# Moving the addition of the transposed row maxima from VectorE to TensorE and ScalarE

### Which function is being tuned?

```python
h = concatenate([tokens(x), txt], axis=1)          # (64, 193, 128)
h = h + block(layernorm(h))                        # the block is below
h = h + gate * (layernorm(h) @ W_sel + b_sel)      # one expert of 16 per image

def block(x):
    h1 = ln(mamba(x) + x)
    q, k, v = heads(h1 @ mha_in_w.T + mha_in_b)    # 8 heads of 16
    s = einsum('bhqd,bhkd->bhqk', q, k) / sqrt(16)
    o = einsum('bhqk,bhkd->bhqd', softmax(s, axis=-1), v)
    h2 = ln(o @ mha_out_w.T + mha_out_b + h1)
    return ln(gelu(h2 @ w1.T + b1) @ w2.T + b2 + h2)
```

### Which lines change?

The product that transposes the row maxima now first puts q itself into the PSUM bank with an identity product and then accumulates the transposed maxima on it; for that the transposes become plain matmuls with the identity. ScalarE copies the sum back over q, where VectorE added before. The step `A qaug` thus moves from VectorE to ScalarE and needs no table load there. The order of all steps, on all engines, is laid anew.

```diff
@@ -73,34 +73,34 @@
 
 
 ORDER = (
-    ("F bc 1", 2), ("K x", 1), ("E out", 5), ("F hstore", 1), ("K txt", 0), ("E hres", 4), ("C bc 2", 2),
-    ("E store", 5), ("C bc 3", 2), ("F bcst", 1), ("F bc 0", 1), ("A o0", 3), ("E wsel", 4), ("A mt1", 3),
-    ("E gbm", 4), ("A st10", 3), ("K mm0", 0), ("K mm1", 0), ("E y2", 4), ("A st11", 3), ("C sum 6", 2), ("K mm2", 0),
-    ("C sum 7", 2), ("C drv 1", 1), ("A pv1", 3), ("C g", 2), ("K pos", 0), ("C scan 0", 1), ("B sel1", 3),
-    ("F mean", 0), ("C out", 2), ("C drv 2", 1), ("A var", 2), ("B o1", 3), ("C hc 0", 1), ("B ao", 3),
-    ("C scan 1", 1), ("F var", 0), ("E2 sq", 3), ("C skip", 1), ("F rstd", 0), ("E2 var", 3), ("C sum 0", 1),
-    ("F x0", 0), ("C dec 3", 1), ("C scan 2", 1), ("E2 rstd", 3), ("F in_u", 0), ("A rstd", 2), ("C hc 1", 1),
-    ("C dec 4", 1), ("A nrm", 2), ("C sum 1", 1), ("C drv 3", 1), ("F u", 0), ("F in_z", 0), ("E2 nrm", 3),
-    ("C hc 2", 1), ("F zs", 0), ("E f1a", 3), ("C scan 3", 1), ("A qk", 2), ("E ga", 3), ("C drv 4", 1),
-    ("A qk_ev", 2), ("A v", 2), ("C drv 5", 1), ("E f1b", 3), ("A v_ev", 2), ("E gb", 3), ("A s00", 2), ("C hc 3", 1),
-    ("E f2", 3), ("A max00", 2), ("C dec 5", 1), ("C scan 4", 1), ("A s01", 2), ("E3 sq", 3), ("C sum 2", 1),
-    ("A max01", 2), ("C dec 6", 1), ("E3 var", 3), ("C drv 6", 1), ("A mt0", 2), ("E3 rstd", 3), ("F xp", 0),
-    ("A qaug0", 2), ("E3 nrm", 3), ("A st00", 2), ("C hc 4", 1), ("F xd", 0), ("C sum 3", 1), ("A pr00", 2),
-    ("E hh", 3), ("C scan 5", 1), ("A st01", 2), ("F dt", 0), ("A pr01", 2), ("F sp_v", 0), ("C scan 6", 1),
-    ("A pv0", 2), ("F sp_e", 0), ("E4 mean", 3), ("E4 sq", 3), ("A o_ev0", 2), ("E4 var", 3), ("F poly0", 0),
-    ("C hc 5", 1), ("A sel0", 2), ("E4 rstd", 3), ("F sp_q", 0), ("E4 xm", 3), ("C drv 7", 1), ("A rd0", 2),
-    ("A s10", 2), ("F sp_l", 0), ("C sum 4", 1), ("E msum", 3), ("A max10", 2), ("C dec 7", 1), ("F poly1", 0),
-    ("E lg", 3), ("A s11", 2), ("E top", 3), ("C sum 5", 1), ("A max11", 2), ("E lge", 3), ("E gate", 3),
-    ("F dtl", 0), ("A qaug1", 2), ("E gbc", 3), ("F dts", 0), ("C hc 6", 1), ("A pr10", 2), ("E gbias", 3),
-    ("C scan 7", 1), ("A pr11", 2), ("F dtu", 0), ("C dec 0", 0), ("C hc 7", 1), ("C drv 0", 0), ("C dec 1", 0),
-    ("E outa", 3), ("B o_ev1", 2), ("B rd1", 2), ("A sq", 1), ("F sq", -1), ("C dec 2", 0),
+    ("E out", 5), ("E2 nrm", 4), ("C hc 1", 2), ("C scan 2", 2), ("A qk", 3), ("C scan 3", 2), ("E f1a", 4),
+    ("C sum 1", 2), ("C hc 2", 2), ("A v", 3), ("E f1b", 4), ("C drv 4", 2), ("A s00", 3), ("C hc 3", 2), ("E f2", 4),
+    ("A max00", 3), ("C drv 5", 2), ("C sum 2", 2), ("C scan 4", 2), ("E3 var", 4), ("A s01", 3), ("E3 rstd", 4),
+    ("F xp", 1), ("A max01", 3), ("F xd", 1), ("E3 nrm", 4), ("C dec 6", 2), ("F bcst", 1), ("K txt", 0), ("E hh", 4),
+    ("F dt", 1), ("C hc 4", 2), ("E hres", 3), ("A mt0", 3), ("F sp_v", 1), ("C scan 5", 2), ("A qaug0", 3),
+    ("E4 mean", 4), ("F sp_e", 1), ("A st00", 3), ("E4 sq", 4), ("A pr00", 3), ("E4 var", 4), ("C drv 6", 2),
+    ("E4 rstd", 4), ("A st01", 3), ("C sum 3", 2), ("F poly0", 1), ("A pr01", 3), ("E4 xm", 4), ("C scan 6", 2),
+    ("C dec 7", 2), ("A pv0", 3), ("A o_ev0", 3), ("E msum", 4), ("C hc 5", 2), ("E lg", 4), ("A sel0", 3),
+    ("A rd0", 3), ("E top", 4), ("F bc 0", 1), ("A s10", 3), ("F sp_q", 1), ("C sum 4", 2), ("A max10", 3),
+    ("E wsel", 4), ("E lge", 4), ("F sp_l", 1), ("F poly1", 1), ("A s11", 3), ("E gate", 4), ("F dtl", 1),
+    ("C sum 5", 2), ("A max11", 3), ("A o0", 3), ("C hc 6", 2), ("E gbm", 4), ("A mt1", 3), ("K mm0", 0),
+    ("E gbc", 4), ("C drv 7", 2), ("A qaug1", 3), ("K mm1", 0), ("F dts", 1), ("C scan 7", 2), ("E y2", 4),
+    ("K mm2", 0), ("A st10", 3), ("C sum 6", 2), ("F dtu", 1), ("A pr10", 3), ("E gbias", 4), ("C hc 7", 2),
+    ("C dec 0", 1), ("A st11", 3), ("C drv 0", 1), ("F bc 1", 1), ("K x", 0), ("C sum 7", 2), ("A pr11", 3),
+    ("C drv 1", 1), ("E outa", 4), ("A pv1", 3), ("K pos", 0), ("C g", 2), ("F mean", 0), ("C scan 0", 1),
+    ("B o_ev1", 3), ("F sq", 0), ("B sel1", 3), ("F var", 0), ("B rd1", 3), ("C out", 2), ("C dec 1", 1),
+    ("C drv 2", 1), ("A sq", 2), ("B o1", 3), ("F rstd", 0), ("A var", 2), ("C hc 0", 1), ("B ao", 3), ("A rstd", 2),
+    ("F x0", 0), ("C skip", 1), ("E2 sq", 3), ("C scan 1", 1), ("E2 var", 3), ("F in_u", 0), ("E2 rstd", 3),
+    ("C dec 2", 1), ("C drv 3", 1), ("C dec 3", 1), ("A nrm", 2), ("C sum 0", 1), ("F u", 0), ("F in_z", 0),
+    ("C bc 2", 1), ("F hstore", 0), ("F zs", 0), ("A qk_ev", 2), ("E ga", 3), ("A v_ev", 2), ("E gb", 3),
+    ("C dec 4", 1), ("C bc 3", 1), ("E store", 4), ("E3 sq", 3), ("C dec 5", 1),
 )
 LAG = {"K": -1, "F": 0, "C": 1, "A": 2, "B": 3, "E": 3}
 LAGS = tuple(lag for _, lag in ORDER)
 A_OR_B = "AB"
 IN_GELU = ("E ga", "E gb")
 IN_SILU = ("F u", "F zs")
-NO_TABLE = ("F sq", "F sp_q", "F xd", "F sp_v", "A sq", "A qk_ev", "A v_ev", "A o_ev0", "B o_ev1", "E2 sq",
+NO_TABLE = ("F sq", "F sp_q", "F xd", "F sp_v", "A sq", "A qk_ev", "A v_ev", "A qaug0", "A qaug1", "A o_ev0", "B o_ev1", "E2 sq",
             "E3 sq", "E4 sq", "E outa")
 
 
@@ -480,6 +480,13 @@
                              ACT.Copy)
                 last.then_inc(s["v_done"], 1)
 
+            def q_augment(b):
+                def f(a, _):
+                    act.wait_ge(s["mt_mm"], PAIR * a + b + 1)
+                    A(qT[:, :, b * T:b * T + T], ap[:, 0, 0:W].rearrange("p (e k) -> p e k", e=GRP), ACT.Copy
+                      ).then_inc(s["qaug_done"], 1)
+                return f
+
             def probs(b, t):
                 n = KTILES[t][1]
 
@@ -561,6 +568,7 @@
                  "E4 sq": square(4, sq4, fe[:, 0, 0:W], "ln4_mean", e3_c, "ln4_out"), "E4 rstd": invert(4, sq4, fe[:, 1, 0:W]),
                  "E lge": expert, "E outa": gated_out}
                 | {f"C dec {c}": decay(c) for c in range(NCH)}
+                | {f"A qaug{b}": q_augment(b) for b in range(PAIR)}
                 | {f"A pr{b}{t}": probs(b, t) for b in range(PAIR) for t in range(2)}
                 | {f"{A_OR_B[b]} o_ev{b}": o_evac(b) for b in range(PAIR)}
                 | {f"{A_OR_B[b]} rd{b}": inv_sum(b) for b in range(PAIR)}))
@@ -715,10 +723,12 @@
 
                 def f(a, _):
                     pe.wait_ge(s["max_done"], 4 * a + 2 * b + 2)
+                    mm(ap[:, 0, 0:W].rearrange("p (e k) -> p e k", e=GRP), ident_s[:, :], qT[:, :, b * T:b * T + T],
+                       True, False)
                     for e in range(GRP):
                         for t, (k0, n) in enumerate(KTILES):
-                            last = pe.transpose(ap[:, 0, e * T + k0:e * T + k0 + n],
-                                                negm[0:n, t, e, :, :].rearrange(flat), ident_s[0:n, 0:n])
+                            last = mm(ap[:, 0, e * T + k0:e * T + k0 + n], negm[0:n, t, e, :, :].rearrange(flat),
+                                      ident_s[0:n, 0:n], False, e == GRP - 1 and t == 1)
                     last.then_inc(s["mt_mm"], 1)
                 return f
 
@@ -998,14 +1008,6 @@
                                     AX.X, ALU.max, negate=True).then_inc(s["max_done"], 1)
                 return f
 
-            def q_augment(b):
-                def f(a, _):
-                    V.wait_ge(s["mt_mm"], PAIR * a + b + 1)
-                    q = qT[:, :, b * T:b * T + T]
-                    V.tensor_tensor(q, q, ap[:, 0, 0:W].rearrange("p (e k) -> p e k", e=GRP),
-                                    ALU.add).then_inc(s["qaug_done"], 1)
-                return f
-
             def o_second(a, _):
                 V.wait_ge(s["rd_done"], PAIR * a + PAIR)
                 V.tensor_tensor(oT[:, :, 1, :], o_sb[:, :, :], rden[:, :, :], ALU.mult).then_inc(s["o1_done"], 1)
@@ -1086,7 +1088,7 @@
                  "E top": top, "E gate": gate_out, "E gbc": gate_copy, "E gbias": gate_bias}
                 | {f"C drv {c}": drive(c) for c in ON_DVE} | {f"C scan {c}": scan(c) for c in range(NCH)} | {f"C hc {c}": times_c(c) for c in range(NCH)}
                 | {f"A max{b}{t}": maxima(b, t) for b in range(PAIR) for t in range(2)}
-                | {f"A qaug{b}": q_augment(b) for b in range(PAIR)} | {"B o1": o_second})
+                | {"B o1": o_second})
 
 
 # ---- launch: the host only lays the data out ----
```

### What did one profiled run look like?

One profiled execution on the slowest core, in us unless ns is written; L12 is line 12 of the kernel. 1 busy time (PEld: TensorE's weight loads), 2 busy tenths in 40 slices (PEclk: granted clock), 3 DMA queues, 4 the chain that ended last, 5 costly groups with the idle time before them and its releaser, 6 DMA issues.

```text
span 2635.4 us, 34766 instructions
## 1 busy us (share of the span) xinstructions
PE 2331.3 (88%) x13210; PEld 1374.3 (52%) x13210; DVE 2403.1 (91%) x2155; ACT 1649.4 (63%) x2758; POOL 122.0 (5%) x164
## 2 busy tenths in 40 slices
PE   5789999999999999999999999999999999999775
PEld 3445555555555555555555555555555555555442
DVE  2999999999999999999999999999999999999931
ACT  2456666666766666676666676666666666666532
POOL 0000000000000000000000000000000000000000
PEclk9899999999999999999999999999999999999986
DMA  4323333232332332333323233332223333322200
GB/s 148 123 82 124 105 128 105 102 124 84 127 105 104 115 116 102 106 118 113 105 102 124 84 127 105 128 105 102 110 98 117 114 105 111 120 99 87 83 9 10
DMA packets 69113, 274.98 MB, mean 104 GB/s; under 512 B 8539, under 2 KB 30948, under 8 KB 65252
## 3 DMA queue, kind: packets, MB, share of 16 engines
q1 hardware_dynamic: 66900, 268.55, 28.8%
q0 software_dynamic: 2048, 4.23, 0.6%
HBM read 258.52 MB, written 14.23 MB: 103 GB/s over the span
## 4 chain that ended last, share of the span: by engine, by line
DVE 49%; PE 33%; issue 9%; ACT 8%; DMA 0%; SPq 0%; DVEq 0%; POOLq 0%; POOL 0%; ACTq 0%
DVE hst L962 20%; PE yp L572 13%; PE fe L572 12%; PE ap L572 8%; DVE hst L974 8%; DVE hst L947 7%; DVE negm L996 5%; DVE cen L829 3%; ACT dec L462 2%; ACT pT L489 2%; DVE dtu L829 2%; ACT sq L395 1%; DVE x L829 1%; ACT sq L388 1%; ACT dtu L441 1%
## 5 line engine op out<-in xcount | busy, mean ns | idle before, releaser
L962 DVE TENSOR_TENSOR_SCAN hst<-dec,hst 128x1544 f32<-128x1544 f32 x256 | 858.8, 3365 | 0.0
L572 PE MATMUL yp<-hst,ident_s 128*128 128x386 f32 x2048 | 759.0, 515 | 11.5 <-DVE hst L974 11.5
L462 ACT ACTIVATE dec<-dt,a_neg 128x384 f32<-128x384 f32 x1024 | 541.6, 604 | 92.8 <-DVE hst L962 88.7
L572 PEld LDWEIGHTS yp<-hst,ident_s 128*128 128x128 f32 x2048 | 390.2, 198 | 301.6 <-issue 75.2
L974 DVE TENSOR_TENSOR hst<-hst,bc_rep 128x1544 f32<-128x1544 f32 x256 | 449.8, 1757 | 0.0
L947 DVE TENSOR_TENSOR hst<-dtu,bc_rep 128x1544 f32<-128x1544 f32 x256 | 443.9, 1755 | 2.2 <-PE yp L572 1.5
L489 ACT ACTIVATE pT<-ap 128x1544 f32<-128x1544 f32 (+1 forms) x128 | 186.2, 1455 | 317.5 <-PE ap L572 316.8
L996 DVE TENSOR_REDUCE negm<-ap 128x8 f32<-128x1544 f32 (+1 forms) x128 | 224.0, 1750 | 17.7 <-PE ap L572 17.7
L572 PE MATMUL fe<-x,tap_s 128*128 128x386 f32 x512 | 174.9, 495 | 7.3 <-DVE x L829 7.3
L572 PE MATMUL ap<-kT,qT 32*128 32x193 f32 (+1 forms) x2048 | 125.2, 361 | 56.6 <-ACT rden L505 48.9
L572 PEld LDWEIGHTS fe<-x_t,tokw_s 112*128 112x128 f32 x1344 | 161.1, 196 | 17.8 <-issue 9.1
(11 more groups left out here) (146 smaller groups left out, 2846.3 us busy)
## 6 DMA issues: line engine op xcount, KB each, us to landing
bc_rep<-bc_scratch SPq DMA_DIRECT2D x256, 772.0 KB, 5.2
x_t<-in_xh SPq DMA_DIRECT2D x32, 1176.0 KB, 9.2
h_scratch<-h_new SPq DMA_DIRECT2D x32, 193.0 KB, 5.7
h_res<-h_scratch SPq DMA_DIRECT2D x32, 193.0 KB, 2.6
out<-outb SPq DMA_DIRECT2D x32, 193.0 KB, 6.0
wsel<-in_wexp POOLq DMA_DIRECT2D x64, 64.5 KB, 2.1
h_new<-in_txt SPq DMA_DIRECT2D x32, 128.0 KB, 2.5
bc_scratch<-xd SPq DMA_DIRECT2D x32, 48.2 KB, 1.6
```

Of the source, the lines that this page charges most:

```text
L462: last = A(dec[:, slot, j, :, 1:T], src, ACT.Exp, scale=a_neg[:, k:k + 1])
L572: return pe.matmul(out_ps, lhsT, rhs, start=first, stop=last)
L962: V.tensor_tensor_scan(x, dec[:, slot, :, :, :].rearrange("p j b t -> p (j b t)"), x, 0.0, ALU.mult, ALU.add).then_inc(s["scan_done"], 1)
```

### How fast was the old version?

| what | value |
|---|---|
| time, median of 3 runs | 2639.42 us (2634.63 to 2639.96) |
| the profiled execution: its time, its span | 2637.26 us, 2635.4 us |
| VectorE (DVE) busy | 2403.1 us, 91% |
| TensorE (PE) busy, weight loads (PEld) | 2331.3 us, 88%; 1374.3 us, 52% |
| ScalarE (ACT) busy | 1649.4 us, 63% |
| GpSimd (POOL) busy | 122.0 us, 5% |
| chain that ended last, by engine | DVE 49%, PE 33%, issue 9%, ACT 8% |
| mean granted TensorE clock | 0.956 of full speed |

### Did it help?

Slower: a run takes 0.96% more time than it did.

The changed kernel takes 2659.85 us (median of 6 runs, 2658.96 to 2664.72) where the kernel before, on the same chips, takes 2636.99 us (2629.36 to 2639.96): a ratio of 1.0096, 95% interval 1.0079 to 1.0112. It is 23 us slower.

A forecast was written before the change was run, and what follows sets the result against it. The prediction took VectorE as the tightest engine, TensorE close behind: 2639 - 35 = 2604 us if only VectorE's work counted, about a third of the gain lost to TensorE, so 2615 us, range 2588 to 2652 us.

The forecast's parts named there:

- The price on TensorE: Identity product and plain float32 products instead of transposes: about +1.06 us for each of 64 images, +68 us.
- The step that failed: TensorE, idle for 304 us, comes near VectorE's load: about a third of the 35 us gain lost, leaving 24 us.
- The other step that failed: Row-maxima additions on VectorE, busy 2403.1 of 2635.4 us: all 35.1 us lie on the tight engine; alone, 2604 us.
- The strongest way to the other side: TensorE becomes the bound, its 68 us appear as VectorE waits: about 2672 us; chance of slower 0.25.
- The relief through fewer gaps on TensorE: State sums on TensorE: eight instructions took 4.08 us once, 2.76 us elsewhere, so fewer gaps may speed some work.

### Why was the prediction wrong?

The forecast was a gain of 24 us, 2615 us: VectorE is the tightest engine, it loses 35 us of work, and about a third of that is lost because TensorE gets 68 us more. Measured were 2659.85 us, 23 us slower than before. The range up to 2652 us did not hold it.

The main cause: the added identity product and the plain products in place of the transposes hold TensorE about 1.16 us longer per image, and in the changed kernel TensorE sets the time (78% of the chain). The changed kernel without these products (and so without q in the scores) took 2615.57 us, faster than the kernel before, so they cost 44 us, or 48 us with each run set against the kernel before on its own chip. Products of about the same length that feed nothing, issued elsewhere on TensorE, brought the loss back, 2674.85 us.

Point by point:

- The price on TensorE was about right: 1.06 us per image forecast, 1.16 us by the starts of the products. In total that is 74 us instead of 68.
- The step that failed was to let only about a third of VectorE's 35 us, some 12 us, be lost to these 68 us, because TensorE was idle for 304 us. Measured were 44 to 48 us in the new order. In the order of before, the new operations took 2671.79 us where the kernel before took 2640.27 us on the same chip: 32 us lost, with VectorE's work already taken off. The idle time was not the room that it was taken for: 205 us of it (the sum of TensorE's waits for ScalarE) were round trips, a product, ScalarE's work on it, the next product. With the products that sum stayed, 208 us in the order of before; in the new order, where it is smaller, it was 124 us without them and 125 us with them. What the products did fill is waits for VectorE: from 88 to 71 us in the order of before, from 120 to 74 us in the new one.
- In the order of before, the rest of the 74 us went in part to the clock: TensorE's idle time fell only from 304 to 290 us, and the mean granted clock rose from 0.956 to 0.967 of full speed, which is 28 us less of withheld full-speed time (116 us, 2635.4 x 0.044, against 88 us, 2670.3 x 0.033); how much of it TensorE's work felt is not measured.
- The other step that failed was to take VectorE's 91% as a sign that its work counts one for one. In the order of before, ScalarE's copy in place of VectorE's addition, without the added products, gained nothing (2645.11 us, ratio 1.0031 to the kernel before), and with the products on TensorE it made no difference whether VectorE or ScalarE copied the sum (2671.24 and 2671.79 us). A chain that lies on VectorE for 49% and on TensorE for 33% is here that of two engines that are close to each other, and the one that got more work took the chain over, 78%.
- The new order had no term in the sum. Alone, with the old operations, it took 2662.18 us, a loss of 22 us. There the chain lies on VectorE for 59% and on TensorE for 14%, TensorE waits 49.5 us for the addition itself, and taking the addition off VectorE gained 47 us. So the change as made is a sum of three, each against the kernel before on its own chip: the new order costs 22 us with the old operations, the addition taken off VectorE gains 47 us, and the products cost 48 us, 23 us in all. That the 35 us of work were worth 47 us is due to that order and its waits; the forecast did not see it, and the gain hides a part of what the products cost.
- The strongest way to the other side was named rightly, TensorE as the bound, with 2672 us; it was given too small a chance. As it said, part of the loss shows as waits of VectorE: in the new order the products raise its wait for the state sums from 4.2 to 32.9 us and that for a layer norm from 60.4 to 74.1 us. The relief through fewer gaps on TensorE, which the forecast also named, was there in the order of before, as above, but not in the changed kernel: its mean clock is 0.941, near that of the new order with the old operations (0.939) and a little below that without the products (0.945). So the lower clock comes with the order, for the most part.

What stays open: which steps of the new order cost the 22 us (one VectorE instruction got 15 us longer with it, see the last section; no run shows how much of that the time felt), and whether TensorE's round trips to ScalarE are what hides the gain for VectorE in the order of before. The second is read from the waits, and no run took one of these round trips away.

### What carries over to other kernels?

Idle time of an engine is room only if the work that is to fill it can be issued during it: look at who ends each gap, and count gaps that end with the answer to the engine's own last product as part of its load (here these gaps kept their length, and only those that ended with another engine's work shrank). When two engines are near each other, moving work from one to the other pays the difference of two prices and not the price that is removed; test the price that is added by itself first, with products that feed nothing. And an order of steps that was laid for one set of operations is judged with those operations: here the same order lost 22 us with the old ones and, without the added products, allowed a gain of 25 us.

### What was not expected of the hardware?

One VectorE instruction that the change does not touch took 1022 ns before and 1482 ns after on the mean (32 times, 14.7 us in all). In the round shown it runs beside a GpSimd product that is 0.4 us ahead of it; in the kernel before, that GpSimd product ran 8 us ahead of it, at 1342.83 us. First the kernel after, then the kernel before:

```profile
1362.87 1.06 POOL L343 TENSOR_TENSOR oT<-o_sb,rden 128x386 f32<-128x386 f32 x1
...
1363.28 1.47 DVE L839 SCALAR_TENSOR_TENSOR dtu<-sp_l,ln_unit,dtu 128x772 f32<-128x772 f32 x1
```

```profile
1342.83 1.35 POOL L343 TENSOR_TENSOR oT<-o_sb,rden 128x386 f32<-128x386 f32 x1 [56.25 <-ACT rden L507]
...
1351.18 1.02 DVE L829 SCALAR_TENSOR_TENSOR dtu<-sp_l,ln_unit,dtu 128x772 f32<-128x772 f32 x1
```

The new order with the old operations shows it as well (1498 ns), the new operations in the old order do not (1022 ns), so it belongs to the order. The Trainium skill, "SBUF — State Buffer", section Who interferes with whom, says that a VectorE instruction with two SBUF inputs contends with a GpSimd instruction that reads SBUF. The trace agrees: the instruction is 0.45 us longer where the two overlap, and in the changed kernel the three of the 32 that do not overlap took 1.02 us. No run moved the GpSimd product alone, but its start differs from round to round, and the VectorE instruction ended 0.82 to 0.83 us behind the end of the GpSimd product in all 29 overlaps of the changed kernel. The run without TensorE's added products shows the same lag with other starts:

```profile
874.22 1.01 POOL L343 TENSOR_TENSOR oT<-o_sb,rden 128x386 f32<-128x386 f32 x1
874.44 1.62 DVE L837 SCALAR_TENSOR_TENSOR dtu<-sp_l,ln_unit,dtu 128x772 f32<-128x772 f32 x1
...
1104.96 2.10 DVE L837 SCALAR_TENSOR_TENSOR dtu<-sp_l,ln_unit,dtu 128x772 f32<-128x772 f32 x1
1105.21 1.02 POOL L343 TENSOR_TENSOR oT<-o_sb,rden 128x386 f32<-128x386 f32 x1
```

So the VectorE instruction does most of its work only when the GpSimd product is over, even where it began 0.25 us ahead of it: a GpSimd product of 1 us can cost VectorE as much.
